# Layer norms that centre first and scale behind the products, in a fused perceiver block

### What is the reference?

```python
def _layernorm(x, axis=-1, eps=1e-05):
    m = jnp.mean(x, axis=axis, keepdims=True)
    v = jnp.var(x, axis=axis, keepdims=True)
    return (x - m) / jnp.sqrt(v + eps)

def _dyn_quant(x):
    s = jnp.maximum(jnp.max(jnp.abs(x), axis=-1, keepdims=True) / 127.0, EPS)
    q = jnp.clip(jnp.round(x / s), -127.0, 127.0)
    return (q, s)

def _L0_attn_ref(x, ...):
    kv_c = x @ Wkd.T + bkd
    q_c = x @ Wqd.T + bqd
    k_r = (x @ Wkr.T + bkr).reshape(b, s, H, DR)
    ...

def _L0_ffn_ref(x, ...):
    logits = jnp.einsum('ed,btd->bte', gate_w, x)
    scores = jax.nn.sigmoid(logits) + gate_b
    ...
    shared_out = jax.nn.silu(x @ w1_shared) * (x @ w3_shared) @ w2_shared
    h1 = jnp.einsum('btd,edc->btec', x, w1_routed)
    h2 = jnp.einsum('btd,edc->btec', x, w3_routed)
    h3 = jax.nn.silu(h1 * h2)
    ...

x = x + _L0_xattn_ref(_layernorm(x, axis=-1), ctx_2048, ...)
x = x + _L0_attn_ref(_layernorm(x, axis=-1), ...)
x = x + _L0_ffn_ref(_layernorm(x, axis=-1), ...)
```

### What does the change do?

The first norm stays as it is. In the second and third, VectorE adds the residual with a running row sum, takes the mean from it and writes `y` as the centred row; the statistics and the inverse deviation come behind it, and the inverse deviation (`small[:, 61:62]`) is multiplied in where the products are read: the down projection, the rotary keys, the gate's exponential and both expert products. The rounding loses its clip ahead of the transposes; the copy behind the transposes clips instead, and the first such copy moves from ScalarE to VectorE. The maximum of the attention's output is finished in one operation. The numbers of dummy products change in six places.

```diff
-            act.wait_ge(xqT_mm, 1)
-            copy(xqT[:, :], misc[:, 0:256].bitcast(BF16)).then_inc(xqT_ready, 1)
...
-            def h1_copy(n, func=ACT.Copy):
+            def h1_copy(n, func=ACT.Identity):
...
-                nc.scalar.activation(h1c[n % 2], proj[n % 2][:, 0:FH], func).then_inc(f_h1c, 1)
+                nc.scalar.activation(h1c[n % 2], proj[n % 2][:, 0:FH], func, scale=small[:, 61:62]).then_inc(f_h1c, 1)
...
-            nc.scalar.activation(lg[:, 0, :], misc[:, 0:NE], ACT.Exp, scale=-1.0).then_inc(gate_e, 1)
+            act.wait_ge(neg_rstd, 1)
+            nc.scalar.activation(lg[:, 0, :], misc[:, 0:NE], ACT.Exp, scale=small[:, 62:63]).then_inc(gate_e, 1)
...
-            def layer_norm(n):
+            def centre(n, addend):
+
+                nc.vector.tensor_tensor_reduce(x[:, :], x[:, :], addend, 1.0, 0.0, ALU.add, ALU.add,
+                                               accum_out=small[:, 56:57]).then_inc(row_sum, 1)
+                v.wait_ge(row_sum, n)
+                nc.vector.tensor_scalar(small[:, 57:58], small[:, 56:57], -1.0 / D, None, ALU.mult).then_inc(row_mean, 1)
+                v.wait_ge(row_mean, n)
+                nc.vector.tensor_scalar(y[:, :], x[:, :], small[:, 57:58], None, ALU.add).then_inc(y_ready, 1)
                 link(nc.vector.bn_stats(st[:, 0:6], x[:, :]))
                 nc.vector.bn_aggr(mv[:, :], st[:, 0:6]).then_inc(stats, 1)
-                normalise(n)
...
-                scales(src if n == 0 else None, small[:, 32:33], small[:, 33 + n:34 + n], small[:, 35:36])
-                link(nc.vector.tensor_scalar(tmp[:, :], src, small[:, 35:36], QMAX, ALU.mult, ALU.min))
-                link(nc.vector.tensor_scalar(tmp[:, :], tmp[:, :], -QMAX, ROUND, ALU.max, ALU.add))
+                if n == 0:
+                    scales(src, small[:, 32:33], small[:, 33:34], small[:, 35:36])
+                link(nc.vector.tensor_scalar(tmp[:, :], src, small[:, 35:36], ROUND, ALU.mult, ALU.add))
...
-                nc.vector.tensor_copy(xqT[:, :], misc[:, 0:256].bitcast(BF16)).then_inc(xqT_ready, 1)
+                nc.vector.tensor_scalar(xqT[:, :], misc[:, 0:256].bitcast(BF16), QMAX, -QMAX, ALU.min, ALU.max).then_inc(xqT_ready, 1)
...
             v_evac(7)
+            xqT_copy(0)
...
+            link(nc.vector.tensor_scalar(small[:, 54:55], small[:, 54:55], QEPS * QMAX, None, ALU.max))
...
-            link(nc.vector.tensor_reduce(small[:, 32:33], small[:, 54:56], AX.X, ALU.max))
+            link(nc.vector.tensor_scalar(small[:, 34:35], small[:, 55:56], small[:, 54:55], 1.0 / QMAX, ALU.max, ALU.mult))
+            link(nc.vector.reciprocal(small[:, 35:36], small[:, 34:35]))
...
-            nc.vector.tensor_tensor(x[:, :], x[:, :], tmp[:, :], ALU.add).then_inc(x_second, 1)
-            v.wait_ge(x_second, 1)
-            layer_norm(1)
+            centre(1, tmp[:, :])
...
-            nc.vector.tensor_tensor(tmp[:, :], proj[0][:, :], bias_b[:, :], ALU.add).then_inc(down_r, 1)
+            v.wait_ge(rstd, 2)
+            nc.vector.scalar_tensor_tensor(tmp[:, :], proj[0][:, :], small[:, 61:62], bias_b[:, :], ALU.mult, ALU.add).then_inc(down_r, 1)
...
-            link(nc.vector.tensor_tensor(x[:, :], wop[:, :], x[:, :], ALU.add))
-            link(nc.vector.bn_stats(st[:, 0:6], x[:, :]))
-            nc.vector.bn_aggr(mv[:, :], st[:, 0:6]).then_inc(stats, 1)
-
-            normalise(2)
+            centre(2, wop[:, :])
             lo13(0, 1)
             yT_lo(2)
             nc.vector.tensor_copy(tmp[:, :], misc[:, :]).then_inc(yT32, 1)
...
-                    nc.vector.tensor_tensor(vv[g], h1c[g], h2p[g], ALU.mult).then_inc(f_v, 1)
+                    nc.vector.scalar_tensor_tensor(vv[g], h2p[g], small[:, 61:62], h1c[g], ALU.mult, ALU.mult).then_inc(f_v, 1)
...
-            keep_warm(pvp, 10)
+            keep_warm(pvp, 22)
...
             integer_product(woT, 1)
-            keep_warm(proj[1], 18)
+            keep_warm(proj[1], 9)
...
             y_transposes(1)
-            keep_warm(proj[1], 4)
+            keep_warm(proj[1], 3)
...
-            keep_warm(pvp, 14)
+            keep_warm(pvp, 6)
             y_transposes(2)
-            keep_warm(pvp, 4)
+            keep_warm(pvp, 3)
```

More of the change, by code:

```diff
@@ L165, in build @@
         hi_done, lo_done = sem("hi_done"), sem("lo_done")
-        x_second, x_bias, bk_in, qrn_r, ropeq_step, f_lo13h = sem("x_second"), sem("x_bias"), sem("bk_in"), sem("qrn_ready"), sem("rope_q_step"), sem("f_lo13_half")
+        x_bias, bk_in, qrn_r, ropeq_step, f_lo13h = sem("x_bias"), sem("bk_in"), sem("qrn_ready"), sem("rope_q_step"), sem("f_lo13_half")
         x_in, wq_in, wo_in, small_in, mask_in = sem("x_in"), sem("wq_in"), sem("wo_in"), sem("small_in"), sem("mask_in")
@@ L176, in build @@
         stats, vareps, rstd = sem("ln_stats"), sem("ln_var_eps"), sem("ln_rstd")
+        neg_rstd, row_sum, row_mean = sem("ln_neg_rstd"), sem("ln_row_sum"), sem("ln_neg_mean")
         wq_q, wo_q = sem("wq_quantised"), sem("wo_quantised")
@@ L397, in _ @@
             inverse_deviation(2)
+            gp.wait_ge(rstd, 3)
+            nc.gpsimd.tensor_scalar(small[:, 62:63], small[:, 61:62], -1.0, None, ALU.mult).then_inc(neg_rstd, 1)
         @block.scalar
@@ L960, in _ @@
                 v.wait_ge(kr_mm, j + 1)
-                nc.vector.tensor_tensor(krn[:, 512 * j:512 * (j + 1)], sps[:, 512 * j:512 * (j + 1)],
-                                        brope[:, 512 * j:512 * (j + 1)], ALU.add).then_inc(krn_r, 1)
+                nc.vector.scalar_tensor_tensor(krn[:, 512 * j:512 * (j + 1)], sps[:, 512 * j:512 * (j + 1)], small[:, 61:62],
+                                               brope[:, 512 * j:512 * (j + 1)], ALU.mult, ALU.add).then_inc(krn_r, 1)
             lo(11)
@@ L1106, in product @@
                 if n == 0:
-                    nc.vector.tensor_tensor(h3[0][:, 0:FH], h1c[0], h2p[0], ALU.mult).then_inc(f_h3, 1)
+                    v.wait_ge(rstd, 3)
+                    nc.vector.scalar_tensor_tensor(h3[0][:, 0:FH], h2p[0], small[:, 61:62], h1c[0], ALU.mult, ALU.mult).then_inc(f_h3, 1)
                 else:
-                    nc.vector.tensor_tensor(vv[g], h1c[g], h2p[g], ALU.mult).then_inc(f_v, 1)
+                    nc.vector.scalar_tensor_tensor(vv[g], h2p[g], small[:, 61:62], h1c[g], ALU.mult, ALU.mult).then_inc(f_v, 1)
             def weigh(n):
```

### What does the profiler show before the change?

One profiled execution on the slowest core, in us unless ns is written; L12 is line 12 of the kernel. 1 busy time (PEld: TensorE's weight loads), 2 busy tenths in 40 slices (PEclk: granted clock), 3 DMA queues, 4 the chain that ended last, 5 costly groups with the idle time before them and its releaser, 6 DMA issues.

```text
span 351.4 us, 5254 instructions
## 1 busy us (share of the span) xinstructions
PE 329.5 (94%) x2018; PEld 276.8 (79%) x2018; DVE 265.7 (76%) x408; ACT 202.8 (58%) x288; POOL 15.0 (4%) x42
## 2 busy tenths in 40 slices
PE   6999999999998998989998897989899999999995
PEld 5678778777876776668876696788799999999993
DVE  2799744663554456876689989768999999999984
ACT  4626625042454436650467687466587887878861
POOL 1200000000010000012000200200000000000000
PEclk9999999999999999999999999999999999999999
DMA  6997301200022200233784679264599999999300
GB/s 200 415 373 253 119 2 30 120 2 1 2 71 57 83 2 0 92 121 101 308 296 140 207 274 392 100 248 164 194 359 329 364 337 335 353 322 337 117 2 30
DMA packets 17768, 63.71 MB, mean 181 GB/s; under 512 B 2352, under 2 KB 2480, under 8 KB 15824
## 3 DMA queue, kind: packets, MB, share of 16 engines
q1 hardware_dynamic: 17056, 61.02, 49.4%
q0 software_dynamic: 688, 2.36, 2.4%
HBM read 63.11 MB, written 0.26 MB: 180 GB/s over the span
## 4 chain that ended last, share of the span: by engine, by line
PE 65%; DVE 20%; ACT 5%; DMA 4%; issue 3%; SPq 1%; POOL 0%; POOLq 0%; DVEq 0%; ACTq 0%
PE proj L1147 10%; PE proj L1149 10%; PE proj L1148 9%; PE pvp L1577 6%; DVE hl L697 6%; PE sps L1269 3%; PE pvp L1291 3%; PE tps L1279 3%; PE pvp L1581 3%; PE sps L1147 3%; PE sps L1148 3%; PE sps L1149 3%; ACT hl L403 2%; DMA raw<-in_wv 2%; DMA raw<-in_wqu 2%
## 5 line engine op out<-in xcount | busy, mean ns | idle before, releaser
L403 ACT ACTIVATE hl<-raw 128x2048 fp32r<-128x2048 f32 (+3 forms) x39 | 55.8, 1431 | 22.0 <-PE proj L1149 10.4
L403 ACT ACTIVATE hl<-area 128x1408 fp32r<-128x1408 f32 (+1 forms) x39 | 54.0, 1416 | 4.4 <-PE tps L1149 4.4
L1147 PE MATMUL proj<-hl 128*128 128x512 f32 x128 | 52.4, 409 | 2.8 <-DVE hl L766 2.0
L1149 PE MATMUL proj<-hl 128*128 128x512 f32 x128 | 50.1, 391 | 0.0
L1148 PE MATMUL proj<-hl 128*128 128x512 f32 x128 | 49.9, 390 | 0.0
L1036 DVE TENSOR_TENSOR hl<-area,hl 128x1408 fp32r<-128x1408 f32 x26 | 42.1, 1618 | 1.2 <-ACT hl L403 1.1
L697 DVE TENSOR_TENSOR hl<-raw,hl 128x2048 fp32r<-128x2048 f32 (+1 forms) x19 | 40.2, 2117 | 3.3 <-ACT hl L403 3.3
L1147 PEld LDWEIGHTS proj<-hl 128*128 128x128 f32 x128 | 24.0, 188 | 10.5 <-DVE hl L766 2.4
L1577 PE MATMUL pvp<-hl,cTh 128*128 128x512 f32 x102 | 26.5, 395 | 2.6 <-DVE hl L1042 2.6
L1149 PEld LDWEIGHTS proj<-hl 128*128 128x128 f32 x128 | 24.0, 188 | 5.4
L1148 PEld LDWEIGHTS proj<-hl 128*128 128x128 f32 x128 | 24.1, 188 | 4.2
(11 more groups left out here) (258 smaller groups left out, 687.1 us busy)
## 6 DMA issues: line engine op xcount, KB each, us to landing
area<-in_w1r SPq DMA_DIRECT2D x12, 704.0 KB, 7.3
area<-in_w3r SPq DMA_DIRECT2D x12, 704.0 KB, 9.7
area<-in_w2r SPq DMA_DIRECT2D x12, 512.0 KB, 5.0
raw<-in_wom SPq DMA_DIRECT2D x4, 1024.0 KB, 4.8
raw<-in_ctx SPq DMA_DIRECT2D x3, 1024.0 KB, 12.6
raw<-in_wqu SPq DMA_DIRECT2D x4, 768.0 KB, 4.4
raw<-in_w1r SPq DMA_DIRECT2D x4, 704.0 KB, 7.1
raw<-in_w3r SPq DMA_DIRECT2D x4, 704.0 KB, 9.0
```

The source lines that it names most:

```text
L403: return nc.scalar.activation(o, i, ACT.Copy)
L1147: nc.tensor.matmul(o, w[0], m[0], start=start, stop=False)
L1149: return nc.tensor.matmul(o, w[0], m[1], start=False, stop=stop)
```

### What were the times without the change?

| | |
|---|---|
| median of three runs | 353.21 us |
| the profiled execution's own time | 353.23 us |
| its span | 351.4 us |
| TensorE busy | 329.5 us (94%) |
| VectorE busy | 265.7 us (76%) |
| ScalarE busy | 202.8 us (58%) |
| GpSimd busy | 15.0 us (4%) |
| chain that ended last: TensorE, VectorE, ScalarE, DMA | 65%, 20%, 5%, 4% |

### Faster or slower?

The edit hardly moved the run time (-0.48%).

The kernel after took 351.97 us (median of 20 runs, 350.06 to 353.67); the kernel before, timed beside it, 353.44 us (20 runs). The ratio is 0.9952, 95% interval 0.9936 to 0.9969: about 1.7 us faster by the ratio and 1.5 by the medians, where 3.1 were forecast. From the 353.21 us that the forecast started from, the ratio gives 351.5 us, near the upper end of its range (348.8 to 351.9). The profiled execution took 351.95 us with a span of 350.0 us, 1.4 us less than the 351.4 of before.

What follows compares the result with a forecast made beforehand. The kernel was taken to hang on a serial chain (VectorE's vector, TensorE's transposes, the products), not on an engine's total. From 353.21 us, 0.35 + 0.4 + 0.87 + 1.5 = 3.1 us off gave 350.1 us, range 348.8 to 351.9.

Steps and rivals of the forecast that it cites:

- the second norm's gain: Second norm: statistics and GpSimd's power leave the path, `y` comes 1.75 us earlier, but only 0.87 us is counted.
- The first quantisation: Rounding in the first quantisation loses one pass over 512 columns, 0.44 us and its hop; 0.35 us booked.
- The second quantisation: A pass and one tiny operation go, about 0.65 us; dummies ahead of the transposes eat some, leaving 0.4.
- The twelve dummies ahead of the transposes: In the second quantisation these stay and eat some of the about 0.65 us, leaving 0.4.
- the saturated transfers: Behind the second norm: DMA share 1.01, VectorE's weight splitting releases transfers, chain waits 6.34 us for one; 0.87 us passes.
- its slower case: All 22 first dummies last 10.2 us, first product 3.6 us late, second norm's gain drowns in transfers: 354.9 us, chance 0.04.
- The third norm: `y` comes 1.75 us earlier; behind it the gate's copy and the comparison slip against TensorE, so 1.5 us counted.
- The expert loop: Products with a scale cost VectorE some 0.05 us each there; its idle 3.8 us cover that.
- The first dummies: At the start, from 10 (4.64 us) to 22, ending near 8.8 us if the rest run faster, when little waits.

### Why was the prediction right in its direction and half off in its size?

The main cause of the measured outcome: the change made the kernel faster by 1.5 us (1.7 by the ratio) and not by 3.1 or more, because the second norm's gain ran into a transfer, that of the first query-up weights. In the profiled execution it was issued 2.23 us earlier and landed 0.14 us earlier, and TensorE waited 2.5 us behind it instead of 0.4. With four loads of a later stage (2.1 MB) moved behind that transfer, the changed kernel took 349.35 us instead of 351.97, and the old kernel, with the same move, 352.97 instead of 353.20: the change is then worth 3.6 us. Moving them gave nothing measurable to the old kernel and 2.4 us of span to the changed one, at a granted clock of 1.00 in both of its profiles, and no other part of the change was touched. So this cause is shown, not only argued. What is not shown is that all of the distance between the medians is the transfer's: seven of the twenty executions of the changed kernel had a mean granted clock of 0.994 to 0.995 and were its longest (352.73 to 353.67 us); the other thirteen had a median of 351.53.

Point by point, in the order of the forecast:

- **The first quantisation was to give 0.35 us. It gave none.** The pass did go, and VectorE ended the key part behind it 0.3 us earlier (22.89 us instead of 23.18). But then it waited 0.53 us for TensorE's next product and went on at 23.42 us; before, it went on at 23.27 without that wait. Behind it the copy of the transposed rows, 0.33 us, which the change moved from ScalarE onto VectorE, stands in VectorE's list ahead of the second weight's scales. ScalarE took these up at 36.07 us (36.00 before), and the second stage started at 43.07 us against 43.00. It is not the later first product: with the loads moved, that product came 0.62 us earlier, TensorE lost most of the lead in a wait for VectorE at 17.4 us, and the second stage started at 43.04 us. The step that failed was to count a pass of VectorE as time that the end would see, where TensorE's own products end no earlier.
- **The second quantisation was to give 0.4 us, and gave 0.47** (the integer product at 160.74 us instead of 161.18, from a start 0.03 late). The twelve dummies ahead of the transposes ate a part, as forecast: VectorE had the rows ready at 159.45 us, and the dummies ended at 159.80.
- **The second norm was to bring `y` 1.75 us earlier, and brought it 1.7.** That part of the path was sized right, though its terms as written (0.71 + 0.2 + 0.58 + 0.3 less 0.2) add up to 1.6: from the end of the addition to `y` it was 1.94 us before and 0.23 after, so the hops around GpSimd cost more than the 0.3 allowed for them.
- **Of that, 0.87 was to pass the saturated transfers; here the sum broke.** With the quantisation's 0.4 I let 1.27 us pass, on the reasoning that VectorE's splitting of weights, held back by the statistics behind `y`, releases the transfers, and that their landing moves with it. Neither half held. The first of these requests started 1.55 us earlier (166.40 us instead of 167.95), but the transfer that the chain waits for was issued 2.23 us earlier, because the split that releases it follows from `y` over TensorE's product and not from the statistics. And it landed 0.14 us earlier. The same transfer behind the same loads took 8.4 us in the profile of the changed kernel, 6.6 in the one with 10 dummies at the start, 6.8 in the one with dummies in TensorE's wait, 6.3 before, and 4.7 with the loads out of its way. So the landing is not a fixed time behind the request. Between three profiles of the changed kernel it varied by 1.8 us, and the changed kernel, whose TensorE is ready at 179.8 us, waited for it 0.7 us in one and 2.5 us in another; the old one arrived at 182.0 and waited 0.4. With the loads out of the way the whole 2.2 us passed. The prediction had the drowning of this gain in the transfers only as a part of its slower case, with a chance of 0.04. Why the transfer took 8.4 us and not 6.7 in that execution is not known. The Trainium skill says in "DMA: Bandwidth & Descriptors", section "Queues, rings and completion order", that all transfers issued from one sequencer share one row of rings and that each DMA engine consumes their descriptors in ring order. This case's runs agree: out from behind 2.1 MB, a transfer issued at the same time took 4.7 us instead of 8.4. They don't tell this from a plain sharing of bandwidth.
- **The third norm was to give 1.5 us and gave 1.2 to 1.3.** `y` came 1.79 us earlier beyond the 0.17 inherited. The gate took 0.25 of that back (its product came 1.80 us earlier, and its exponential with a scale vector took 0.28 us instead of 0.18), ScalarE's activation with a scale vector 0.1 (0.56 us instead of 0.47), and the ends of the first and the last expert another 0.2. The mechanism was right, the size a little off.
- **The expert loop was to carry the dearer products for free, and did.** The product on VectorE went from 0.514 to 0.580 us, and TensorE kept its 6.23 us for each expert. No table load came back into the loop.
- **The first dummies were to cost nothing, and cost nothing** as far as the second stage shows (43.07 us, and 43.04 where the first product came 0.62 us earlier), though they ended at 9.4 us instead of the 8.8 that I had worked out.

In sum: 0 + 0.13 (the second quantisation and the second norm together, at the transfer) + 1.24 = 1.4 us between the two profiles, against 0.35 + 0.4 + 0.87 + 1.5 forecast. So the direction came right by the third norm, for the reason given. Two terms failed: the first quantisation's 0.35 us, and 1.1 of the 1.27 that were to pass the transfer.

### What carries over to other kernels?

A gain that reaches a transfer is worth only what the transfer's landing moves, so look at what stands ahead of it in its queue and not only at when it is issued. Here loads that are first read at 228 us stood ahead of one that was needed at 180, and moving them behind was worth more than the change itself had brought so far, but only after the change: the same move in the kernel before was worth nothing. Look also at the list of the engine that receives the transfer: a wait for data that an early step doesn't read still holds that step when it stands behind it in the list. And a pass that leaves one engine's list is a gain only if what that engine needs next is ready: here VectorE was done 0.3 us earlier and waited 0.53 us for TensorE.

### What did the hardware show that was not expected?

GpSimd's tiny addition to the variance took 0.22 us in the kernel before, where VectorE was idle, and 1.43 us in the kernel after, where VectorE runs a two-input operation over the same time (timeline of the kernel after, GpSimd, then VectorE):

```profile
234.39 1.43 POOL L332 TENSOR_SCALAR small<-mv 128x1 f32<-128x1 f32 x1 [6.29 <-DVE mv L716]
235.90 0.57 POOL L334 TENSOR_TENSOR small<-small,power 128x1 f32<-128x1 f32 x1
```

```profile
234.14 1.59 DVE L1046 TENSOR_TENSOR hl<-area,hl 128x1408 fp32r<-128x1408 f32 x1
```

It ended 0.09 us after VectorE's operation, and the same happened behind the second norm (1.63 us). The negated inverse deviation was still ready 1.3 us before the gate needed it. The Trainium skill, "SBUF — State Buffer", section "SBUF: two separate sides", says that the pair of ports that VectorE and GpSimd share is an exclusive lock, taken also by a VectorE operation with two SBUF inputs against a GpSimd operation that reads SBUF; the two durations here agree with that.

With 10 dummies at the start TensorE's granted clock fell in two of three profiles: in the changed kernel after TensorE had idled 2.40 us ahead of the first product, and in the old kernel with the loads moved after 2.42 us. In the profile of the old kernel it had idled 1.99 us and stayed at 1.00, and so it did with 22 dummies, where TensorE did not idle there (first product and windows of the changed kernel with 10 dummies; then the first product of the old kernel, and of the old kernel with the loads moved):

```profile
7.92 0.50 PE L1154 MATMUL proj<-hl 128*128 128x512 f32 x1 [2.40 <-DVE hl L774]
```

```profile
6.00:8.00 2.00, 0.07 (x1) 0.08 (x1) 1.22 (x3) 1.39 (x3) 0.00 (x0) 1.00 1.05 405
8.00:10.00 2.00, 2.00 (x6) 1.58 (x7) 2.00 (x4) 1.86 (x4) 0.00 (x0) 0.58 1.10 402
```

```profile
7.99 0.50 PE L1147 MATMUL proj<-hl 128*128 128x512 f32 x1 [1.99 <-DVE hl L766]
8.00 0.50 PE L1147 MATMUL proj<-hl 128*128 128x512 f32 x1 [2.42 <-DVE hl L766]
```

After the fall the products stood 0.43 us apart instead of 0.23, the step from the 2.4 to the 1.2 GHz level, for about 3.4 us. It cost almost nothing there: the second stage started at 43.04 us in the old kernel with the fall and at 43.00 without, and at 43.20 us in the changed kernel with 10 dummies, against 43.07 with 22.
